# State-space layers with a centred residual, LayerNorm kept off GpSimd, and products by turns with transposes

### What is the reference?

```python
def layer_norm(z, scale, bias, eps=1e-05):
    mu = jnp.mean(z, axis=-1, keepdims=True)
    var = jnp.var(z, axis=-1, keepdims=True)
    return (z - mu) * jax.lax.rsqrt(var + eps) * scale + bias

def s4_block(u, log_dt, Alog, Aim, Cre, Cim, D, Wout, bout):
    ...
    K = 2.0 * jnp.real(jnp.einsum('hn,hnl->hl', Cd, vand))
    y = jnp.fft.irfft(jnp.fft.rfft(u, n=n) * jnp.fft.rfft(K, n=n), n=n)[..., :Lq]
    y = jax.nn.gelu(y + D[:, None] * u)
    z = jnp.einsum('oh,bhl->bol', Wout, y) + bout[None, :, None]
    z1, z2 = jnp.split(z, 2, axis=1)
    return z1 * jax.nn.sigmoid(z2)

for i in range(4):
    h = s4_block(layer_norm(h), ...) + h      # the norm runs over the 64 channels
```

### What does the change do?

The residual is kept centred: the product that turns a gated unit back has a centring matrix (identity less 1/64 in blocks of 64) for the identity, and small products with a matrix of 1/64 columns give the means, which are summed in `sums` and added to `us` once, after the last layer. The row sums and the subtraction of the mean go away. GpSimd takes no part: VectorE scales `us` by the next layer's scale into `uu` as each unit is summed, multiplies by the reciprocal deviation and adds the bias in one instruction over all of `uu`, and makes all four of the products after the recurrence. The copies of the output weights move from before the mode products to after `sbt`. The transposes of a bank stand between the products of later banks, on both sides of the recurrence, and the copies of the modes to SBUF are shared by ScalarE and VectorE. All four projections are issued before the first turn back, the first two as soon as their half is there. The last layer is a step of its own for TensorE as well.

```diff
-        bias_now = cut(32640, D)
+        centring, meaning = cf[:, 0:P], cf[:, P:P + 2]
+        squares4 = work_a[:, 0:2048].rearrange("p (t d) -> p t d", d=D)
+        sums = lnw[:, 5]
...
-
-            def centre(l, u):
-                pool.wait_ge(s["mean_ready"], l * POOL_UNITS + u + 1)
-                mean = lnw[:, 0, 8 * u:8 * u + 8].rearrange("p (k a) -> p k a", a=1).broadcast_to([P, 8, D])
-                pool.tensor_tensor(xc4[:, 8 * u:8 * u + 8], unit(us, u), mean, ALU.add).then_inc(s["cen_pool"], 1)
-
-            def step(l, last=False):
-                for u in range(4):
-                    pool.wait_ge(s["nrm_ready"], l * 4 + u + 1)
-                    pool.tensor_tensor(unit(uu, u), xc4[:, 8 * u:8 * u + 8],
-                                       bias_now.rearrange("p (a d) -> p a d", a=1).broadcast_to([P, 8, D]), ALU.add)\
-                        .then_inc(s["uu_ready"], 1)
-                pool.wait_ge(s["rec_ready"], l + 1)
-                pool.tensor_tensor(by_chunk(m4[:, 1]), xa[:, 0], every_chunk(lax[:, 3]), ALU.mult)\
-                    .then_inc(s["pm_ready"], 1)
-                if not last:
-                    for u in range(POOL_UNITS):
-                        centre(l, u)
-            step(0)
-            with pool.Fori(1, NL - 1) as l:
-                step(l)
-            step(NL - 1, True)
...
             def squares(l, u):
-                if u < POOL_UNITS:
-                    act.wait_ge(s["cen_pool"], l * POOL_UNITS + u + 1)
-                else:
-                    act.wait_ge(s["cen_ready"], 12 + l * (4 - POOL_UNITS) + u - POOL_UNITS + 1)
-                A(sq4[:, 8 * u:8 * u + 8], xc4[:, 8 * u:8 * u + 8], ACT.Square).then_inc(s["sq_out"], 1)
+                act.wait_ge(s["cen_ready"], 12 + l * 4 + u + 1)
+                A(squares4[:, 8 * u:8 * u + 8], unit(us, u), ACT.Square).then_inc(s["sq_out"], 1)
...
-                for k in range(4):
+
+                def modes_sbuf(k):
                     act.wait_ge(s["xc_ps"], l * 4 + k + 1)
                     A(x4[:, 4 * k:4 * k + 4].rearrange("p g n -> p (g n)"), ps[:, k, :], ACT.Copy)\
                         .then_inc(s["x4_out"], 1)
-                for k in range(4):
-
+
+                def imaginary(k):
                     act.wait_ge(s["xm_ps"], l * 4 + k + 1)
                     hp, hh = k // 2, 16 * (k % 2)
                     src = ps[64:128, k, :].rearrange("p (h c) -> p h c", h=16)[:, :, 0:28]
                     A(xa[64 * hp:64 * hp + 64, 1, :, hh:hh + 16, :], src.rearrange("p h (i b) -> p i h b", i=7),
                       ACT.Copy).then_inc(s["xa_out"], 1)
+
+                modes_sbuf(0)
+                imaginary(0)
+                modes_sbuf(2)
+                for k in range(1, 4):
+                    imaginary(k)
                 for k in range(4):
                     act.wait_ge(s["y_ps"], l * 4 + k + 1)
                     A(yg[:, 4 * k:4 * k + 4, :], ps[:, 4 + k, :].rearrange("p (g t) -> p g t", g=4),
@@ -820,14 +803,10 @@
                     act.wait_ge(s["z_ps"], l * 4 + u + 1)
                     A(sg[:, u], ps[:, 4 + u, :], ACT.Sigmoid, bias=bcur[:, 1:2]).then_inc(s["sig_done"], 1)
 
-                gate(0)
-                gate(1)
-                gate(2)
+                for u in range(4):
+                    gate(u)
                 if not last:
-                    squares(l, 0)
-                gate(3)
-                if not last:
-                    for u in range(1, 4):
+                    for u in range(4):
                         squares(l, u)
...
+                pe.wait_ge(s["uu_ready"], l + 1)
+                pe.wait_ge(s["vt_in"], l * 16 + 16)
+                to_modes(0)
+                to_modes(1)
+                modes_turned(0)
+                to_modes(2)
+                modes_turned(1)
+                to_modes(3)
+                modes_turned(2)
+                modes_turned(3)
+
+                if past(l):
+                    pe.wait_ge(s["mean_out"], l)
...
-                for k in range(4):
+
+                def from_modes(k):
+                    if k % 2 == 0:
+                        pe.wait_ge(s["st_ready"], l * 2 + k // 2 + 1)
+                    for g in range(4 * k, 4 * k + 4):
+                        for q in range(4):
+                            ins = pe.matmul(ps[32 * q:32 * q + 32, 4 + k, P * (g % 4):P * (g % 4) + P],
+                                            sbt[:, 4 * g + q, :], back(pt[:, 4 * g + q, :]), start=False,
+                                            stop=True, skip_group_check=True)
+                    ins.then_inc(s["y_ps"], 1)
+
+                def gelu_turned(k):
                     pe.wait_ge(s["yg_ready"], l * 4 + k + 1)
                     for g in range(4):
                         ins = pe.transpose(ps[:, k, P * g:P * g + P], yg[:, 4 * k + g, :], ident)
                     ins.then_inc(s["t1_ps"], 1)
+
+                from_modes(0)
+                from_modes(1)
+                gelu_turned(0)
+                from_modes(2)
+                gelu_turned(1)
+                from_modes(3)
+                gelu_turned(2)
+                gelu_turned(3)
...
                 def turned_back(u):
                     pe.wait_ge(s["gl_ready"], l * 4 + u + 1)
                     for g in range(4):
-                        ins = pe.transpose(ps[:, u, P * g:P * g + P], gl[:, u, P * g:P * g + P], ident)
+                        ins = mm(ps[:, u, P * g:P * g + P], gl[:, u, P * g:P * g + P], centring)
-                pe.wait_ge(s["yt_out_a"], l * 2 + 2)
-                pe.wait_ge(s["yt_out_d"], l * 2 + 2)
-                pe.nop().then_inc(s["wait_taken"], 1)
-                z(0)
-                z(1)
-                turned_back(0)
-                z(2)
-                turned_back(1)
-                z(3)
-                turned_back(2)
-                turned_back(3)
+
+                def means():
+                    for u in range(4):
+                        for g in range(4):
+                            ins = mm(ps[:, 4, 8 * u + 2 * g:8 * u + 2 * g + 2], gl[:, u, P * g:P * g + P], meaning)
+                    ins.then_inc(s["mean_ps"], 1)
+
+                for jp in range(2):
+                    pe.wait_ge(s["yt_out_a"], l * 2 + jp + 1)
+                    pe.wait_ge(s["yt_out_d"], l * 2 + jp + 1)
+                    pe.nop().then_inc(s["wait_taken"], 1)
+                    z(2 * jp)
+                    z(2 * jp + 1)
+                for u in range(4):
+                    turned_back(u)
+                means()
             step(0)
-            with pe.Fori(1, NL) as l:
+            with pe.Fori(1, NL - 1) as l:
                 step(l)
+            step(NL - 1, True)
...
-            def stats(u, order):
-
-                w = lnw[:, 0, 8 * u:8 * u + 8]
-                order(v.reduce_sum(w, unit(us, u), axis=AX.X))
-                if u < POOL_UNITS:
-
-                    TS(w, w, -1.0 / D, None, ALU.mult).then_inc(s["mean_ready"], 1)
-                else:
-                    order(TS(w, w, -1.0 / D, None, ALU.mult))
-                    TT(xc4[:, 8 * u:8 * u + 8], unit(us, u), bc(w, D), ALU.add).then_inc(s["cen_ready"], 1)
+            od(v.memset(sums, 0.0))
+            od(v.memset(meaning, 0.0))
+            for jj in range(2):
+                od(v.memset(meaning[64 * jj:64 * jj + 64, jj:jj + 1], 1.0 / D))
+            od(TC(centring, ident))
+            for jj in range(2):
+                w = centring[64 * jj:64 * jj + 64, 64 * jj:64 * jj + 64]
+                od(TS(w, w, -1.0 / D, None, ALU.add))
+            for u in range(4):
+                ins = TT(unit(uu, u), unit(us, u), lsb[:, 0:1, 0, :].broadcast_to([P, 8, D]), ALU.mult)
+            od(ins)
...
             def squared(l, u, order):
                 v.wait_ge(s["sq_out"], 12 + l * 4 + u + 1)
-                order(v.reduce_sum(lnw[:, 1, 8 * u:8 * u + 8], sq4[:, 8 * u:8 * u + 8], axis=AX.X))
+                order(v.reduce_sum(lnw[:, 1, 8 * u:8 * u + 8], squares4[:, 8 * u:8 * u + 8], axis=AX.X))
 
             def step(l, last=False):
                 O = Order(v, s["s_order"], l * 128)
                 TS(lnw[:, 2], lnw[:, 1], 1.0 / D, EPS, ALU.mult, ALU.add).then_inc(s["ln_var"], 1)
-                O(TC(bias_now, lsb[:, bass.ds(l, 1), 1, :].rearrange("p a d -> p (a d)")))
                 v.wait_ge(s["ln_sd"], l + 5)
                 O(v.reciprocal(lnw[:, 4], lnw[:, 3]))
-
-                def scale(u):
-                    w = xc4[:, 8 * u:8 * u + 8]
-                    v.wait_ge(s["nrm_part"], l * 4 + u + 1)
-                    TT(w, w, lsb[:, bass.ds(l, 1), 0, :].broadcast_to([P, 8, D]), ALU.mult).then_inc(s["nrm_ready"], 1)
-
                 for u in range(4):
-                    w = xc4[:, 8 * u:8 * u + 8]
-
-                    TT(w, w if past(l) else unit(us, u), bc(lnw[:, 4, 8 * u:8 * u + 8], D), ALU.mult)\
-                        .then_inc(s["nrm_part"], 1)
-                    if u:
```

(98 more changed lines are left out.)

### What does the profiler show before the change?

One profiled execution on the slowest core, in us unless ns is written; L12 is line 12 of the kernel. 1 busy time (PEld: TensorE's weight loads), 2 busy tenths in 40 slices (PEclk: granted clock), 3 DMA queues, 4 the chain that ended last, 5 costly groups with the idle time before them and its releaser, 6 DMA issues. The chain is left out here.

```text
span 1151.4 us, 11601 instructions
## 1 busy us (share of the span) xinstructions
PE 689.7 (60%) x4417; PEld 346.7 (30%) x4423; DVE 847.9 (74%) x1110; ACT 620.9 (54%) x550; POOL 43.8 (4%) x37
## 2 busy tenths in 40 slices
PE   4611346576667566576965992464434644468998
PEld 2400112232232232234322331434323343132333
DVE  6789799899799899975466338757678576855443
ACT  5768599999999999952321220233122331232443
POOL 0000000000000000000000002012030120000000
PEclk9565668788789778787996896676666766778999
DMA  7986611432322232232003009393363900100000
GB/s 286 297 317 239 218 37 64 138 112 73 110 103 99 75 109 95 102 107 45 1 0 146 0 12 281 147 291 147 129 165 146 291 0 0 20 1 0 10 10 19
DMA packets 74261, 127.87 MB, mean 111 GB/s; under 512 B 24352, under 2 KB 58912, under 8 KB 70632
## 3 DMA queue, kind: packets, MB, share of 16 engines
q1 hardware_dynamic: 74216, 127.29, 33.0%
HBM read 92.26 MB, written 35.01 MB: 111 GB/s over the span
## 5 line engine op out<-in xcount | busy, mean ns | idle before, releaser
L878 PE MATMUL ps<-big 128*32 128x128 f32 (+6 forms) x1194 | 254.6, 497 | 70.8 <-POOL big L552 59.3
L878 PEld LDWEIGHTS ps<-big 128*32 128x32 f32 (+6 forms) x1200 | 111.2, 172 | 203.2 <-issue 140.9
L1576 DVE TENSOR_TENSOR big<-big 128x4096 f32<-128x4096 f32 x32 | 140.2, 4420 | 16.6 <-ACT big L681 10.4
L674 ACT ACTIVATE big<-work,lnw,prm 128x1024 f32<-128x1024 f32 x128 | 146.7, 1229 | 2.0 <-PE ps L878 1.6
L878 PE MATMUL ps<-big,amp 128*64 128x512 f32 x512 | 124.2, 641 | 0.0
L681 ACT ACTIVATE big<-big,cst 128x8192 f32<-128x8192 f32 x16 | 114.0, 7125 | 1.1 <-DVE big L1566 1.0
L878 PE MATMUL ps<-work 128*64 128x512 f32 (+2 forms) x192 | 68.8, 676 | 49.1 <-DVE work L1370 29.2
L878 PE MATMUL ps<-pos,cf 128*32 128x128 f32 x512 | 26.7, 341 | 117.6 <-ACT pos L690 117.3
L1563 DVE TENSOR_SCALAR big<-work,prm 128x1024 int32<-128x1024 f32 x128 | 94.0, 808 | 0.6
L851 ACT ACTIVATE big<-ps,big 128x512 f32<-128x512 f32 x64 | 43.9, 687 | 67.4 <-PE ps L878 67.3
L1983 DVE TENSOR_TENSOR big<-big,ps 128x512 f32<-128x512 f32 x64 | 44.1, 688 | 47.4 <-ACT big L851 47.0
(11 more groups left out here) (334 smaller groups left out, 1097.6 us busy)
## 6 DMA issues: line engine op xcount, KB each, us to landing
mode_tables_t<-big SPq DMA_DIRECT2D x16, 1024.0 KB, 5.4
pos<-mode_tables_t SPq DMA_DIRECT2D x32, 512.0 KB, 3.5
mode_tables<-pos SPq DMA_DIRECT2D x32, 512.0 KB, 2.6
big<-mode_tables_t SPq DMA_DIRECT2D x4, 4096.0 KB, 13.4
big<-mode_tables SPq DMA_DIRECT2D x4, 4096.0 KB, 12.4
big<-taps SPq DMA_DIRECT2D x4, 4096.0 KB, 26.3
pos<-rates_and_turns SPq DMA_DIRECT2D x16, 512.0 KB, 7.8
big<-rates_and_turns SPq DMA_DIRECT2D x4, 2048.0 KB, 13.7
```

The source lines that it names most:

```text
L674: ins = A(eb[p][:, j, sc], xq[:, j], ACT.Exp, scale=prm[:, b, st + j, 9 + sc:10 + sc], bias=lsw[:, sc:sc + 1])
L878: return pe.matmul(out, lhsT, rhs, start=start, stop=stop)
L1576: TT(w, w, q, ALU.mult).then_inc(par["mul_done"][p], 1)
```

### What were the times without the change?

| | |
|---|---|
| time, median of three | 1151.99 us |
| the profiled execution | 1153.53 us, span 1151.4 us |
| the four state-space layers in the trace | about 707.6 to 987.5 us |
| one middle layer (from one variance instruction to the next) | 71.5 us |
| busy in the 72 us from 779 | PE 32.5, DVE 53.1, ACT 21.1, GpSimd 11.4 us |
| granted clock over 775 to 788, 788 to 792, 795 to 801 us | 0.50, 0.50, 1.00 |
| granted clock over 818 to 822, 825 to 832, 832 to 844 us | 0.50, 1.00, 1.00 |

### Did it help?

The kernel now needs 1.6% less time.

The kernel after takes 1133.91 us (median of four runs, 1132.25 to 1135.26), against 1153.04 us for the kernel before beside it. The ratio is 0.984, with a 95% interval of 0.9801 to 0.9879: about 19 us faster. Its profiled execution took 1134.64 us, with a span of 1132.8 us.

A forecast was written before the change was run, and what follows sets the result against it. Each layer was taken as one chain with VectorE on most of it. Two middle layers gain 13.2 us, the first 2.4 and the last 1: 16.6 us in all, giving 1135.5 us, range 1127 to 1144.

The forecast's parts named there:

- a layer's opening: From the first multiplication by the reciprocal deviation to the first mode product: 9.5 us becomes 5.0 us, 4.5 us less.
- the multiplications after the recurrence: After the recurrence: four multiplications at 1.08 us instead of 3.0 + 1.08 + 1.08 save about 0.9 us.
- The GELU side: Transposes between products give back 0.4 us; starting the first two projections on half of their input gives 0.9 us.
- The mode side: Transposes between products, with VectorE's four copies into `xa` at 1.23 us each: overlap gives back about 0.9 us only.
- The end of a layer: From the projections' start to the next variance instruction: 17.2 us becomes 18.2 us, 1.0 us worse.
- Constants and added scalings ahead of the first layer: The first layer pays about 4.2 us for constants and four added scalings, and still gains 2.4 us.
- The last layer's end: Projections to the first product after: under 12 us becomes about 18, with late turns, 16 mean products and four additions.
- The slow case of about 1158 us: VectorE's queue 4 us longer at each layer's end, interleaved copies lose 2 us, last layer's means cost 6 more.

### Why was the prediction right, and where its terms missed?

The forecast was 1135.5 us (1127 to 1144) by a gain of 16.6 us; the kernel took 1133.91 and gained 19. The direction, the range and the main terms held, two terms were mis-sized and one had the wrong sign. That the sum came out so close is luck: the stretch from the products with `sbt` to the projections gave 4.2 us more than forecast over the four layers, the stretch from the mode products to the end of the recurrence 6.9 us less, the ends of the first three layers 2.7 us more, and these cancel.

**The main cause is that GpSimd left the norm and the multiplications, together with the smaller norm.** The forecast was that a layer's opening, from the variance instruction to the first mode product, would lose 4.5 us, and the multiplications after the recurrence 0.9 us. The opening went from 10.39 to 5.84 us and the stretch of the multiplications from 7.34 to 6.46 us: 21.7 us in four layers. Runs on either side show where this comes from. With the bias additions and one multiplication given back to GpSimd in the new kernel, it took 1148.0 us instead of 1133.9 (the spans of the two traces differ by 13.0), so 13 to 14 us hang on these two assignments. With all of GpSimd's instructions of these layers moved to VectorE in the old kernel and nothing else changed, it took 1146.3 us beside 1150.6 (ratio 0.9947, 0.9919 to 0.9975), though VectorE had eight more instructions in most layers, three of them centrings that made the end of a layer 2.0 us longer. The opening fell from 10.39 to 8.33 us there, so 2.1 of the 4.5 us of an opening come from taking GpSimd out of it. The other 2.5 us answer, by their length, to the four scalings of 0.6 us, moved to the end of the layer before, where the row sums and centrings that the centred residual made needless left room; no run had the centred residual alone, so this part is argued.

**That the two engines block each other was read off one row before the run, and it is larger than that row.** A multiplication of 128x896 took 3.0 us beside GpSimd and 1.08 alone. A copy of 64x128 took 1.28 us beside GpSimd in the old kernel and 0.22 us in the new one. With GpSimd's additions put back, four multiplications of 128x512 went from 2.50 to 4.63 us, four copies of 128x128 from 0.81 to 3.05, and GpSimd's own additions took 1.58 us each. The Trainium skill, page "SBUF — State Buffer", section "Who interferes with whom", says that a VectorE instruction with two SBUF inputs contends with a GpSimd instruction that reads SBUF, and that a copy in a two-port mode locks the pair for a whole instruction. The trace agrees that both kinds are held up, with these numbers; in which mode the copies ran it does not tell.

**The GELU side, from the first product with `sbt` to the first projection, gained 2.36 us a layer, not 1.3.** The forecast gave 0.4 us for transposes between the products and 0.9 for starting two projections on half of their input. With the transposes behind the products again, on the mode side too, the kernel took 1141.1 us, and this stretch went from 11.25 to 12.73 us: the turns are worth 1.5 us there, and 0.9 at the least by the longest such stretch, 11.9 us, of five traces with the turns. The forecast gave no reason for its 0.4. What it left out is how early the copies of the transposed GELU output can start: the first of them starts 4.3 us after the products begin (813.62 against 809.36 us in the new kernel's timeline), where it waited 7.0 us with the transposes behind, and the second ends with the last products.

**The mode side, from the first mode product to the end of the recurrence, was forecast to gain 0.9 us a layer and lost 0.8.** This is the step that failed. The forecast took VectorE's four copies into `xa`, the recurrence's input, at 1.23 us each as their own cost. That is a quarter of the time of four unequal ones: they took 0.62, 0.61, 2.37 and 1.61 us in that layer of the old kernel. Such a copy took 0.62 us with TensorE idle and up to 2.5 us beside the products of the direct taps. In the new kernel the last copy and the start of the recurrence run beside the tap products: in the second layer the last two copies took 2.57 us together, and the first recurrence instructions 1.47 and 0.74 us instead of 0.42. With the tap products held back until the third step of the recurrence, the copies took 1.33 us for two, the first steps 0.42 to 0.43 us an instruction, and the stretched instructions were those beside the products. The load of the next tables, which starts at the same time, stayed where it was and is not the cause. The stretch was 21.8 us in that single run.

How much of the 0.8 us this explains stays open, as traces scatter: two other runs with the new mode side had 22.5 and 22.6 us where the new kernel had 23.0, and the old mode side with GpSimd's work on VectorE had 22.35 where the old kernel had 22.1, so the loss is 0.1 to 0.8 us. In none of these pairs is there a gain. Moving the transposes back changed nothing here (22.9 us). With the copies of the modes given back to ScalarE as well it was 21.6 us on average in a single run, but its layers scatter by 2.4 us, and whether sharing the copies costs anything stays open.

**The end of a layer, from the first projection to the next variance instruction, came out at 18.2 us, as forecast, but the loss of 1.0 us did not.** The baseline of 17.2 us was one layer; the others had 18.4 and 18.7, and the mean of 18.1 leaves a loss of 0.1. The first sum came 8.2 us after the first projection, as forecast, with VectorE idle for 3 us. With the turns back put between the projections again, this stretch took 16.9 us in the first three layers, but that of the last layer rose from 18.6 to 20.7 us. That kernel's 1130.8 us (ratio to the old kernel 0.9788, 0.974 to 0.9837) cannot be told from the 1133.9 (0.984, 0.9801 to 0.9879).

**The two costs at the edges were sized well.** Constants and added scalings ahead of the first layer were put at 4.2 us and took 3.8. The last layer's end was put at 18 us and went from 11.8 to 18.6: the mean products and what waits for them come after the last sum there, with nothing to hide them. The slow case of about 1158 us does not follow exactly from its three costs: 4 us at each end, 2 us and 6 us add to 20 us with three ends and to 24 with four, 1155.5 or 1159.5 us.

### What carries over to other kernels?

Before an instruction is handed to GpSimd beside a busy VectorE, price it by what VectorE's own instructions take beside it, not by GpSimd's time: taking it back can win even where VectorE is the engine that sets the end. Work that leaves a critical opening is cheapest put where the same change has freed the engine, and a correction that is put off to the end of a loop is paid once, but in the open. Take a baseline of a stretch as the mean of all its repetitions, and ask of each duration on it what the other engines were doing meanwhile.

### What did the runs show of the hardware?

In these kernels TensorE's products with 32-column weights stretch some instructions of VectorE and ScalarE. A copy of 64x448 from PSUM on VectorE took 0.62 us beside products at a granted clock of 0.50, and 1.22 us beside products at 1.00 with no DMA running; ScalarE's copies of the same size took 0.54 us, and 1.87 us beside the tap products. An addition or multiplication of 128x256 in SBUF took 0.42 us alone and up to 2.0 us beside the tap products. The two copies on VectorE in the new kernel's timeline, and the windows around them (engines' busy time in the order PE, PEld, DVE, ACT, POOL, then granted clock, DMA share, GB/s):

```profile
784.42 0.62 DVE L1841 COPY big<-ps 64x448 f32<-64x448 f32 x1 [0.32 <-PE ps L1150]
...
786.60 1.22 DVE L1841 COPY big<-ps 64x448 f32<-64x448 f32 x1 [1.57 <-PE ps L1150]
```

```profile
784.40:785.10 0.70, 0.70 (x16) 0.70 (x20) 0.62 (x1) 0.58 (x1) 0.00 (x0) 0.50 0.00 0
786.60:787.80 1.20, 1.20 (x33) 1.08 (x34) 1.20 (x1) 1.18 (x2) 0.00 (x0) 1.00 0.00 0
```

A copy of 128x512 from PSUM to contiguous places took 0.69 us beside the 128-column transposes; whether the form of the copy or the kind of product spares it was not tried, nor why the products stretch the others. The Trainium skill, page "SBUF — State Buffer", section "Who interferes with whom", says that only the pair of ports shared by VectorE and GpSimd causes contention; these runs, in which GpSimd was idle, differ from that, and the measurement decides.

DMA did not slow VectorE there: at a DMA share of 1.18 over 793 to 795 us of the kernel after, the recurrence's instructions kept their 0.42 us. By the same page and section of the Trainium skill the DMA ports are separate from those of the engines; the trace agrees.

The granted clock of TensorE stood at 0.50 when each layer's products began, though it idled 3.2 us there instead of 15.8; at the end of the layer the last turn back and the 2-column mean products kept it busy for 8.6 us from 833.1 us, and the clock was 0.51 over 833.1 to 839 us and 0.50 over 839 to 845. At the end of the last layer the same 40 matmul records took 4.63 us at a granted 1.00 in the new kernel and 6.59 us at 0.68 with the turns back put between the projections.
